# Attention B of a fused four-layer kernel: another order of TensorE's steps in a round, of one pair of small DMAs, and of the last output tiles

### What does this kernel compute?

```python
# x: (2, 512, 512); 32 query heads, 8 key heads, head size 16
q = rope(heads(layernorm(x) @ Wq)); k = rope(heads(layernorm(x) @ Wk)); v = heads(layernorm(x) @ Wv)
att   = q @ k.T / sqrt(16), causal            # each key head serves 4 query heads
ctx   = softmax(att) @ v
x     = x + merge(ctx) @ Wo
x     = x + experts(layernorm(x))
```

### What does the change do?

Score and key steps, value products and transposes keep their operands and number. In rounds 1 to 13 TensorE's order becomes: score, key 0, value 0, key 1, score, score, key 2, value 1, score, key 3, values 2 and 3, transposes, key 4, score. The place of the transposes in the two-bank order, and VectorE's order, follow. The transposes of set 14 go to a key bank instead of the bank of the value products, and set 15's products wait for ScalarE's copy of that bank instead of VectorE's division (`b_pv` of set 14 still waits for the division of set 13). On the DMA queue `place_max(0, 1)` comes ahead of `turn_keys(NT - 2)`. For the output tiles, `second` can be split in two halves, set 15's transposes stand between the halves of tile 2, `turn(t)` stands ahead of `second(t - 1)` from tile 4 on, and VectorE and ScalarE take the splits and sums in another order. The old loop of TensorE is cut below (it stands in full above).

```diff
--- before.py
+++ after.py
@@ -125,9 +125,9 @@
 CTX_STEPS = SETS - 3
 B_STEPS = [(_q, _c, _i) for _q in range(2) for _c, _i in SET_STEPS]
 for _q in range(SETS - 1):
-    B_STEPS += [(_q + 2, _c, _i) for _c, _i in SET_STEPS[:1] if _q + 2 < SETS]
+    B_STEPS += [(_q + 2, _c, _i) for _c, _i in SET_STEPS[:4] if _q + 2 < SETS]
     B_STEPS += [(_q - 2, "ctx", 0)] if _q >= 2 else []
-    B_STEPS += [(_q + 2, _c, _i) for _c, _i in SET_STEPS[1:] if _q + 2 < SETS]
+    B_STEPS += [(_q + 2, _c, _i) for _c, _i in SET_STEPS[4:] if _q + 2 < SETS]
 STEP_AT = {step: i for i, step in enumerate(B_STEPS)}
 LAST_OF = {0: (BOTH, 1), 1: (1, 2)}
 KEY_BANKS = (4, 6, 7)
@@ -144,6 +144,7 @@
 MAX_AT = 3 * B_HD
 MAX_DN, MAX_W = 2.0 ** -15, -2.0 ** 15
 LOADS = 10
+SPARE_LOAD = SETS * LOADS - 3
 
 
 LOTS = (("lora_a", "gate", "lora_b"), ("b_q", "b_kv", "b_o"))
@@ -162,6 +163,11 @@
 def step_bank(at):
 
     return 4 - 2 * (at % 2) if at < EARLY else 2 * (at % 2)
+
+
+def ctx_bank(quad):
+
+    return KEY_BANKS[SPARE_LOAD % 3] if quad == SETS - 2 else CTX_BANK
 
 
 def y_bank(m):
@@ -520,8 +526,8 @@
             turn_max(0, 0)
             place_max(0, 0)
             turn_max(0, 1)
+            place_max(0, 1)
             turn_keys(NT - 2)
-            place_max(0, 1)
             turn_max(1, 0)
             turn_queries(NT - 1)
             place_max(1, 0)
@@ -1195,11 +1201,11 @@
                     b_exps(q, range(LOADS - 2, LOADS))
             row_hi(3, 0)
             m_high(NT + ST, 1.0)
+            m_high(NT + ST + 1, 1.0)
             row_hi(3, 1)
-            m_high(NT + ST + 1, 1.0)
             m_high(NT + ST + 2, 1.0)
+            m_high(NT + ST + 3, 1.0)
             row_hi(3, 2)
-            m_high(NT + ST + 3, 1.0)
             row_hi(3, 3)
             row_hi(3, 4)
             experts(1)
@@ -1503,17 +1509,19 @@
                     mm = pe.transpose(bk[:, k * P:(k + 1) * P], src[:, k * P:(k + 1) * P], ident[:])
                 mm.then_inc(mt_ps, 1)
 
-            def second(m, name):
+            def second(m, name, first=True, last=True):
 
                 wh = w_hi[name][:].rearrange("p (k n) -> p k n", k=KT)
                 wl = w_lo[name][:].rearrange("p (k n) -> p k n", k=KT)
-                pe.wait_ge(mt_done, m + 1)
-                if m >= 2:
-                    pe.wait_ge(y_added, m - 1)
-                for k in range(KT):
+                if first:
+                    pe.wait_ge(mt_done, m + 1)
+                    if m >= 2:
+                        pe.wait_ge(y_added, m - 1)
+                for k in range(0 if first else KT // 2, KT if last else KT // 2):
                     ks = slice(k * P, (k + 1) * P)
                     mm = three(bank[y_bank(m)][:], mt_hi[:, m % 2, ks], mt_lo[:, m % 2, ks], wh[:, k], wl[:, k], k, KT)
-                mm.then_inc(y_ps, 1)
+                if last:
+                    mm.then_inc(y_ps, 1)
 
             def wide(out_ap, t, name, n, ks=range(KT)):
 
@@ -1678,10 +1686,10 @@
 
                 j, b = set_place(quad)
                 if kt == 0:
-                    if 0 < quad <= CTX_STEPS:
+                    if quad:
                         pe.wait_ge(bctxt, quad)
-                    elif quad:
-                        pe.wait_ge(bctx, quad - CTX_STEPS)
+                    if quad == CTX_STEPS + 1:
+                        pe.wait_ge(bctx, 1)
                 pe.wait_ge(bkept, ST * quad + kt + 1)
                 w = S - kt * P
                 for hh in range(GROUP):
@@ -1695,75 +1703,87 @@
             def b_ctx_turn(quad):
 
                 pe.wait_ge(bctxt, quad + 1)
-                to, turned = bank[CTX_BANK], bctx_ps
+                to, turned = bank[ctx_bank(quad)], bctx_ps
                 if quad < CTX_STEPS:
                     at = STEP_AT[quad, "ctx", 0]
                     pe.wait_ge(bs_read, at - 1)
                     to, turned = bank[step_bank(at)], bs_ps
+                if quad == SETS - 2:
+                    pe.wait_ge(bexp, SPARE_LOAD + 1)
                 for t in range(ST):
                     mm = pe.transpose(to[:, t * P:(t + 1) * P], hs[:, quad % 2, t * P:(t + 1) * P], ident[:])
                 mm.then_inc(turned, 1)
 
-            for q in range(SETS + 2):
-                here = q < SETS
...
+            b_scores(2, 0, 3)
+            b_keys(0, 2)
+            keep_busy(CTX_BANK, 3)
+            b_scores(2, 0, 2)
+            b_keys(0, 3)
+            keep_busy(CTX_BANK, 3)
+            b_scores(2, BOTH, 1)
+            b_keys(0, 4)
+            keep_busy(CTX_BANK, 3)
+            b_scores(2, 1, 3)
+            b_scores(2, 1, 2)
+            for q in range(1, SETS - 2):
+                b_scores(q + 2, 0, 3)
+                b_keys(q, 0)
+                b_pv(q - 1, 0)
+                b_keys(q, 1)
+                b_scores(q + 2, 0, 2)
+                b_scores(q + 2, BOTH, 1)
+                b_keys(q, 2)
+                b_pv(q - 1, 1)
+                b_scores(q + 2, 1, 3)
+                b_keys(q, 3)
+                b_pv(q - 1, 2)
+                b_pv(q - 1, 3)
+                if q >= 2:
                     b_ctx_turn(q - 2)
-                if q == SETS + 1:
-                    second(NT + 3, "b_o")
-                if ahead2:
-                    b_scores(q + 2, 0, 3)
-                if 0 <= q - 2 < CTX_STEPS:
-                    b_ctx_turn(q - 2)
-                if here and q:
-                    b_keys(q, 1)
-                if ahead2:
-                    b_scores(q + 2, 0, 2)
-                if q == SETS - 1:
-                    second(NT + 1, "b_o")
-                if back:
-                    b_pv(q - 1, 0)
-                if here:
-                    b_keys(q, 2)
-                if ahead2:
-                    b_scores(q + 2, BOTH, 1)
-                if back:
-                    b_pv(q - 1, 1)
-                if here:
-                    b_keys(q, 3)
-                if ahead2:
-                    b_scores(q + 2, 1, 3)
-                if q == 0:
-                    keep_busy(CTX_BANK, 3)
-                if back:
-                    b_pv(q - 1, 2)
-                    b_pv(q - 1, 3)
-                if q == SETS - 2:
-                    turn(NT, ctx_b[:, 0], bs_read, len(B_STEPS))
-                    turn(NT + 1, ctx_b[:, 1], bs_read, len(B_STEPS))
-                if ahead2:
-                    b_scores(q + 2, 1, 2)
-                if here:
-                    b_keys(q, 4)
-                if q == SETS - 2:
-                    pe.wait_ge(wlo_done, 9 + 4 + 2 + 4)
-                    second(NT, "b_o")
-                if q == 0:
-                    keep_busy(CTX_BANK, 4)
-                if q == SETS - 1:
-                    turn(NT + 2, ctx_b[:, 2], bs_read, len(B_STEPS))
-                if q == SETS:
-                    turn(NT + 3, ctx_b[:, 3], bs_read, len(B_STEPS))
-                    second(NT + 2, "b_o")
-
-            turn(NT + ST, ctx_b[:, ST], bctx, SETS - CTX_STEPS)
+                b_keys(q, 4)
+                b_scores(q + 2, 1, 2)
+
+            q = SETS - 2
+            b_keys(q, 0)
+            b_ctx_turn(q - 2)
+            b_keys(q, 1)
+            b_pv(q - 1, 0)
+            b_keys(q, 2)
+            b_pv(q - 1, 1)
+            turn(NT, ctx_b[:, 0], bs_read, len(B_STEPS))
+            turn(NT + 1, ctx_b[:, 1], bs_read, len(B_STEPS))
+            b_keys(q, 3)
+            b_pv(q - 1, 2)
+            b_pv(q - 1, 3)
+            b_keys(q, 4)
+            pe.wait_ge(wlo_done, 9 + 4 + 2 + 4)
+            second(NT, "b_o")
+
+            q = SETS - 1
+            b_keys(q, 0)
+            b_ctx_turn(q - 2)
+            b_keys(q, 1)
+            second(NT + 1, "b_o")
+            b_pv(q - 1, 0)
+            b_keys(q, 2)
+            b_pv(q - 1, 1)
+            b_keys(q, 3)
+            b_pv(q - 1, 2)
+            b_pv(q - 1, 3)
+            b_keys(q, 4)
+            turn(NT + 2, ctx_b[:, 2], bs_read, len(B_STEPS))
+
+            b_ctx_turn(SETS - 2)
+            for kt in range(ST):
+                b_pv(SETS - 1, kt)
+            turn(NT + 3, ctx_b[:, 3], bs_read, len(B_STEPS))
+            second(NT + 2, "b_o", last=False)
+            b_ctx_turn(SETS - 1)
+            second(NT + 2, "b_o", first=False)
             for t in range(ST, NT):
-                if t + 1 < NT:
-                    turn(NT + t + 1, ctx_b[:, t + 1], bctx, SETS - CTX_STEPS)
-                second(NT + t, "b_o")
+                turn(NT + t, ctx_b[:, t], bctx, SETS - CTX_STEPS)
+                second(NT + t - 1, "b_o")
+            second(NT + NT - 1, "b_o")
             experts(1)
 
 
@@ -2210,7 +2230,7 @@
 
                 j, b = set_place(quad)
                 step = quad < CTX_STEPS
-                k = CTX_BANK
+                k = ctx_bank(quad)
                 if step:
                     at = STEP_AT[quad, "ctx", 0]
                     k = step_bank(at)
@@ -2287,12 +2307,12 @@
             for q in range(SETS + 2):
                 ahead2 = q + 2 < SETS
                 if ahead2:
```

(86 more changed lines are left out.)

### What did one profiled run look like?

One profiled execution on the slowest core, in us unless ns is written; L12 is line 12 of the kernel. 1 busy time (PEld: TensorE's weight loads), 2 busy tenths in 40 slices (PEclk: granted clock), 3 DMA queues, 4 the chain that ended last, 5 costly groups with the idle time before them and its releaser, 6 DMA issues.

```text
span 971.5 us, 19880 instructions
## 1 busy us (share of the span) xinstructions
PE 916.6 (94%) x6755; PEld 494.8 (51%) x6755; DVE 774.8 (80%) x1812; ACT 598.9 (62%) x1323; POOL 616.0 (63%) x668
## 2 busy tenths in 40 slices
PE   5889999999999999999999999989999788888898
PEld 2445555555455555545555555545556433343454
DVE  6878887887887888788788788889787888885754
ACT  4677676666757566567566666555445488886131
POOL 4788876876868778677687686614388544443111
PEclk9999999999999999999999999999999999999999
DMA  9077476584483666647658547373209721110122
GB/s 341 22 196 169 93 173 142 83 208 124 77 212 59 153 177 101 141 94 173 142 82 210 126 71 169 72 173 72 44 1 159 122 46 39 36 35 13 33 55 87
DMA packets 239108, 109.89 MB, mean 113 GB/s; under 512 B 227249, under 2 KB 227889, under 8 KB 234417
## 3 DMA queue, kind: packets, MB, share of 16 engines
q1 hardware_dynamic: 229520, 66.23, 36.6%
q10 hardware_dynamic: 9504, 42.49, 12.7%
HBM read 49.84 MB, written 2.10 MB: 53 GB/s over the span
## 4 chain that ended last, share of the span: by engine, by line
PE 74%; DVE 13%; ACT 8%; issue 3%; DMA 1%; SPq 1%; ACTq 0%; POOL 0%; DVEq 0%; POOLq 0%
PE bank L1212 16%; PE bank L1214 16%; PE bank L1213 16%; PE bank L1311 3%; PE bank L1313 3%; PE bank L1312 3%; PE bank L1689 3%; PE bank L1331 3%; PE bank L1333 3%; PE bank L1332 3%; DVE smax_b L2242 2%; ACT pt L973 2%; ACT bank L954 2%; PE bank L1623 2%; DVE bw_hi L1923 2%
## 5 line engine op out<-in xcount | busy, mean ns | idle before, releaser
L590 POOL TENSOR_TENSOR rt<-rt 128x512 f32<-128x512 f32 x80 | 101.5, 1272 | 133.5 <-DVE rt L1891 133.5
L1923 DVE SCALAR_TENSOR_TENSOR bw_hi<-bank,rden,bw_hi 128x128 f16<-128x128 f32 (+3 forms) x256 | 123.3, 544 | 60.7 <-ACT bw_hi L992 60.7
L954 ACT ACTIVATE bank<-bank,shift,c_score 128x128 f32<-128x128 f32 (+3 forms) x256 | 147.2, 604 | 2.1
L1906 DVE CUSTOM_DVE_ANT_0 bank<-bank,mask_w 128x512 f32<-128x512 f32 (+3 forms) x256 | 117.9, 520 | 22.9 <-PE bank L1313 22.9
L992 ACT ACTIVATE bw_hi<-bank,rden 128x128 f16<-128x128 f32 (+3 forms) x256 | 114.3, 534 | 23.2 <-DVE rden L1916 23.1
L949 ACT ACTIVATE shift<-smax,c_score 128x4 f32<-128x4 f32 x64 | 19.0, 297 | 156.4 <-DVE smax L1906 156.4
L597 POOL TENSOR_TENSOR arena<-rt,arena 128x512 f16<-128x512 f32 x80 | 92.2, 1156 | 8.6 <-ACT arena L938 7.8
L1212 PE MATMUL bank<-xt,wq_hi 128*128 128x512 f16 x256 | 97.0, 379 | 0.0
L1213 PE MATMUL bank<-xt,wq_hi 128*128 128x512 f16 x256 | 97.0, 379 | 0.0
L1214 PE MATMUL bank<-xt,wq_lo 128*128 128x512 f16 x256 | 97.0, 379 | 0.0
L1212 PE MATMUL bank<-wo_hi,arena 128*128 128x512 f16 x256 | 97.0, 379 | 0.0
(11 more groups left out here) (241 smaller groups left out, 2462.4 us busy)
## 6 DMA issues: line engine op xcount, KB each, us to landing
qcode<-in_q_codes ACTq DMA_DIRECT2D x7, 1024.0 KB, 4.9
qscale<-in_q_scales ACTq DMA_DIRECT2D x7, 1024.0 KB, 7.3
ocode<-in_o_codes ACTq DMA_DIRECT2D x7, 1024.0 KB, 4.9
oscale<-in_o_scales ACTq DMA_DIRECT2D x7, 1024.0 KB, 7.7
kvcode<-in_k_codes ACTq DMA_DIRECT2D x8, 256.0 KB, 7.6
kvcode<-in_v_codes ACTq DMA_DIRECT2D x8, 256.0 KB, 7.9
kvscale<-in_k_scales ACTq DMA_DIRECT2D x8, 256.0 KB, 8.0
kvscale<-in_v_scales ACTq DMA_DIRECT2D x8, 256.0 KB, 8.9
```

Of the source, the lines that this page charges most:

```text
L954: act.activation(a_rows(i, s), a_rows(i, s), ACT.Exp, bias=shift[:, s % 2, c:c + 1], scale=c_score[:, 0:1], accum_out=bank[3][:, SUMS_AT + ...
L1906: dve.tensor_tensor_reduce(bank[bk][:, o:o + (i + 1) * P], bank[bk][:, o:o + (i + 1) * P], mask_w[:, S - (i + 1) * P:S], 1.0, LOWEST, ALU. ...
L1923: dve.scalar_tensor_tensor(out=p_row[:, s % 2, LO_AT[i]:LO_AT[i] + P_STEP * i + 1:P_STEP], in0=turned_back(i, s), scalar=rden[:, s % 2, c: ...
```

### How fast was the old version?

| | |
|---|---|
| time, median of 3 (lowest to highest) | 970.45 us (969.22 to 972.33) |
| profiled execution: its time, its span | 973.37 us, 971.5 us |
| busy over the span: PE, DVE, ACT, POOL | 94%, 80%, 62%, 63% |
| six rounds of attention B, 814.19 to 860.79 us | 46.60 us: PE 39.39, DVE 41.01, ACT 39.67, POOL 21.86 busy |
| output tiles, 897 to 921 us | 24.00 us: PE 20.76, DVE 17.44, ACT 4.45 busy |
| granted TensorE clock in those two stretches | 1.00 (2.4 GHz) |

### Did it help?

New time over old: 0.9846, so faster.

The changed kernel takes 956.17 us (median of 4, 954.79 to 958.81), the kernel before 971.11 us (median of 4): a ratio of 0.9846, 95% interval 0.9828 to 0.9864. The profiled execution of the changed kernel took 958.81 us and spans 957.0 us, against 971.5 us before.

A forecast was written before the change was run, and what follows sets the result against it. The prediction held that the order of TensorE's list, not any engine, bounds attention B's rounds. From 970.45 us it took 11.2 us for the rounds and 3.5 us for the tail, giving 955.7 us, range 950 to 964.

The forecast's parts named there:

- No engine bounds the round, TensorE's order does: Attention B: rounds of 7.77 us leave VectorE idle 0.90 and ScalarE 1.15 us because TensorE comes late with a step.
- Key 1 no longer stands behind a score step that needs VectorE: TensorE's list in attention B: the change frees key 1 from waiting behind such a score step; no separate size given.
- Between key steps lie pieces of at most about 1.3 us of TensorE's work: Attention B rounds: about equal pieces between key steps, none above about 1.3 us, the length of ScalarE's two exponentials meanwhile.
- VectorE needs 6.87 us a round, so 0.9 us is saved: Attention B: 7.77 less 0.90 idle; VectorE then runs nearly without gaps, 6.85 to 6.9 us a round, 0.9 saved.
- TensorE needs a little over 6 us: Attention B: TensorE's own need per round, beside 6.87 us for VectorE and 6.62 for ScalarE.
- Twelve and a half rounds save 11.2 us: Attention B: 0.9 us saved a round, counted for twelve and a half since round 1 still waits for small DMAs.
- Placing set 0's maxima sooner gives nothing at the end: DMA queue order for set 0: no gain at the end, since round 1's wait for set 1's maxima comes later.
- The tail gives 3.5 of 4.6 us: Tail: 1.4 us for set 14's division go, 3.2 for the split's low parts are covered; 3.5 of 4.6 counted.
- The experts behind the tail run without gaps: Experts after the output tiles: TensorE runs there without gaps, so the tail's gain reaches the end.
- Two score steps in a row could make key 2 wait and starve ScalarE: Rival, attention B: rounds grow 0.5 us, thirteen cost 6.5, tail gain lost, 977 us; chance of slower by over 0.3%: 0.04.

### Why was the prediction right in sum, and where it missed?

In one round TensorE makes the five key steps of a set, key 0 to key 4, whose exponentials ScalarE takes, the five score steps of a later set, whose maxima VectorE takes, and the four value products of the set before. The tail is what follows these rounds: from round 14 through the output tiles to the experts.

The main cause of the 15 us is the order of TensorE's instruction list in the rounds of attention B, together with the bank order of the transposes and the order of VectorE's list, which follow it. With the new order of rounds 0 to 13 alone the kernel took 961.79 us, a ratio of 0.9881; these rounds shrank from 111.5 to 102.6 us. The rearranged tail is the other part: alone it gave 965.93 us, a ratio of 0.9932, and shrank from 44.4 to 38.6 us. The work of VectorE and ScalarE did not change; it had been waiting for TensorE.

- *No engine bounds the round, TensorE's order does.* Held. Before, VectorE stood idle 0.90 us and ScalarE 1.15 us in each round of 7.77 us; after, a round that waits for no DMA takes 6.75 us with TensorE, VectorE and ScalarE each 97 to 98% busy.
- *Key 1 no longer stands behind a score step that needs VectorE.* The mechanism was of the right kind, but the wrong key step was named. In the old chain of waits it is key 2 that came late, behind a score step that waited for a maximum and behind value product 0. Moving only the first score step ahead of key 0 gave 7.29 us a round; only the spreading of value products and score steps, with the new place of the transposes and VectorE's new order, gave 7.02 us; both together 6.75 us. So each of the two opens part of the chain, and the second the larger part; which piece of it counts was not tried.
- *Between key steps lie pieces of at most about 1.3 us of TensorE's work.* Held nearly: in the changed kernel's timeline four of the five pieces take 0.9 to 1.1 us, and the one ahead of key 4, two value products and the transposes, 1.4 us.
- *VectorE needs 6.87 us a round, so 0.9 us is saved.* Too cautious: the round fell by 1.02 us. The floor was worked out by taking VectorE's idle time from the round. But when its reductions follow each other without a wait, the next record starts 1.13 us after the start of one that lasts 1.22 us (timeline of the changed kernel, below), so part of each gap that the old order left had been counted as work. VectorE's busy time fell from 6.84 us a round (41.01 us in six) to 6.60 (26.41 us in four) with the same instructions. The Trainium skill, in "Perfetto Trace Analysis", section "DVE / Act Engine Instruction", says that the profile's window of such an instruction runs on until its writes are acknowledged, while the next may start to prefetch once execution is done; the overlap of 0.09 us agrees with it.

```profile
815.09 1.22 DVE L2259 TENSOR_REDUCE smax_b<-bank 128x4 f32<-128x1024 f32 x1
...
816.22 1.22 DVE L2262 TENSOR_REDUCE smax_b<-bank 128x2 f32<-128x1024 f32 x1
```

- *TensorE needs a little over 6 us.* Too low. In the new rounds it is busy 26.29 us in four, 6.57 us each, and the round sits within 0.2 us of that. The old rounds already said so: 39.39 us busy in six is 6.57 us each too.
- *Twelve and a half rounds save 11.2 us.* The term was mis-sized: 8.7 us came between the first key step of round 1 and that of round 14 (101.02 us before, 92.31 after). Thirteen times 1.02 us would have been 13.2. The missing 4.5 us are waits for the small DMAs that carry the maxima: about 2.5 us in round 1 and 1.9 us in three others. Round 1 was expected to cost half a round's saving; it grew from 7.82 to 9.28 us, with two key steps held up for 1.22 and 2.12 us. And rounds 3, 8 and 13 lost 0.8, 0.3 and 0.8 us, which was not foreseen: with the round a microsecond shorter, the DMA that places the second half of the maxima, queued behind a transpose that waits for the next set, was late whenever that transpose took 1.7 us or more. Key 2, which needs it, had had 1.2 us of room before and now had 0.2. With that DMA moved one place up the queue these waits vanished and rounds 0 to 13 took 1.85 us less. The waits of round 1 were not tried.
- *Placing set 0's maxima sooner gives nothing at the end.* Held within 0.3 us: the rounds took 102.57 us without it and 102.28 with it. The reason held too: round 0 became 3.3 us shorter by it (13.27 and 9.97 us), and round 1 took 2.6 us of that back (6.69 and 9.28 us).
- *The tail gives 3.5 of 4.6 us.* Mis-sized the other way: 5.8 us came. All of the 4.6 us went, and so did another wait of 0.8 us, of the product of the first output tile. The trace of the kernel before has it in its list of TensorE's waits, put down to "issue", and it was not counted:

```profile
PE bank L1212 <- issue: 0.8, 1, 0.8
```

  These waits are 5.4 us. The remaining 0.4 us is busy time of TensorE in this stretch, 38.51 us before and 38.15 after. Which piece of the new tail removed which wait was not tried.
- *The experts behind the tail run without gaps.* Not quite: they took 51.48 instead of 50.76 us. The new tail alone costs nothing there, and only the kernels that have both parts do (51.4 to 51.6 us). In them the chain of waits runs through the DMA transposes of the experts' rows (3.29 and 5.08 us) and through ScalarE, whose copy of a row holds up the output that TensorE then waits 0.5 us for:

```profile
914.62 5.08 DMA xt<-rows
...
919.79 0.60 ACT rows L868
920.38 0.50 ACT hidden L1147
...
920.93 0.39 PE bank L1218
```

  Nothing was tried there.
- *Two score steps in a row could make key 2 wait and starve ScalarE.* It did not happen: in rounds 1 to 13 no score step waited for a maximum in the list of TensorE's waits, only 0.7 us in all for the division.

So 955.7 us came within half a microsecond of the measured 956.2 us by luck: two errors met, rounds 1 to 13 at 2.5 us too much and the tail at 2.3 us too little. Two terms that the sum did not have also nearly cancel, 0.5 us less in round 0 and 0.7 us more in the experts. The direction and the two places of the gain were not luck; each part alone brought its share.

### What carries over to other kernels?

Where three engines are each 85 to 88% busy and none full, look for the chain that closes on itself after one round, and for the in-order list that makes it: a step that waits must have as little as possible behind it that another engine is starving for. Spread the large pieces between the steps that feed the other engine, so that each gap is shorter than the work it covers. Then look at every transfer that was just in time in the longer round: shortening the round by a microsecond turned a queue order that had cost nothing into the next wait.

### What did the runs show of the hardware?

The small transpose DMAs of the maxima mostly occupy their queue for 1.20 us, but some of them for 1.4 to 2.6 us, in the kernel before as after. The long ones are not scattered. In the changed kernel the ninth, the nineteenth and the twenty-ninth of these transposes are among them, which is why its late rounds, 3, 8 and 13, lie five rounds apart:

```profile
789.32 2.24 SPq L509 DMA_TRANSPOSE rows<-m_stack  x1
...
823.99 1.73 SPq L509 DMA_TRANSPOSE rows<-m_stack  x1
...
858.09 2.15 SPq L509 DMA_TRANSPOSE rows<-m_stack  x1
```

The same three are long in four of the other traces (1.57 to 2.38 us); in the kernel before and in that with the new tail alone it is the tenth, the twentieth and the thirtieth (1.66 to 2.15 us). What sets this was not tried.

Reductions of 128x1024 from PSUM that follow each other start 1.13 us apart although the record of each lasts 1.22 us. Reordering alone, with no instruction fewer in a round, brought TensorE, VectorE and ScalarE to 97 to 98% busy at the same time with the granted clock at 1.00.
